# A four-layer graph network on one core: loading the sorted edge lists by chunk and laying the words out with masks and small matmuls

## The chip, the cores and the metric

The kernel runs on one NeuronCore of a Trainium2 chip. Its engines run side by side: PE (TensorE, matmuls), DVE (VectorE), ACT (ScalarE), POOL (GpSimd, which issues the indirect DMAs here) and SP (SyncE, which issues the plain ones). The metric is the time of one execution on the device in microseconds (us), as the median of several runs.

## The reference, cut to what matters

200,000 edges (src, dst), sorted by dst, join 6250 nodes of 128 features. Each of four layers normalises the nodes and adds up rows of the result over the edges:

```
h = relu(layernorm(x)); x = x + sage(h)        # L0: mean over edges of h[src], into dst
h = relu(layernorm(x)); x = x + rgcn(h)        # L1: sums of w_b(edge type) * h[src], b = 0, 1, into dst
h = relu(layernorm(x)); x = x + attention(h)   # L2: softmax over edges, rows k, v[dst], into src
h = relu(layernorm(x)); x = x + segment_sum(h[dst], src)   # L3
```

## The kernel before, in words

**Lists.** The kernel first ranks the edges on the chip by destination block and by source block (49 blocks of 128 nodes, `rank_phase`) and deals them into chunks of K = 16 edges of one block (`Dealer`, `Scatterer`). A tile is 128 edges = 8 chunks (CT), and all lists have 1616 tiles (TILES). `by_dst` holds 4 bf16 words an edge: source block, source place in the block, destination place + 1 and type. `by_src` holds 19 int32 words an edge: row of the destination, destination, minus place, 16 attributes. While the first layer sums, `Dealer` also deals the edges by source into `staged`. `mean_phase`, between the first and the second layer, fetches the chunks of `staged` by indirect DMA (POOL, 104 fetches, ring of FETCH = 6 buffers) and stores them to `by_src` (SP), while the other engines finish the layer.

**Sums.** `sum_deal_phase` (L0), `relation_phase` (L1) and `sum_phase` (L3) have the same form. A group is H = 4 tiles, there are QUADS = 404 groups, and a block of lists is 16 tiles = 4 groups (T16, 101 blocks). For each group POOL gathers four times 128 rows of `h_tab`, one indirect DMA per tile, into a ring of RING = 4 row buffers; DVE makes one-hots of each edge's place (`one_hot`: an iota kept in PSUM compared with the words in SBUF); PE multiplies one-hots and rows into PSUM; DVE adds each tile's result to the accumulator of its block. In L0, PE, DVE and ACT deal too; in L1, ACT scales the one-hots by relation weights, and DVE finds marks of guard edges.

**The part around the change.** Each block's words are loaded by SP so that edge p of a tile lies on partition p: `tiles_of` gives 128 x 16 pieces of 8 or 12 bytes (L0 and L3: 2048 pieces; L1: 2048 of `by_dst` and 2048 of `by_src`). In L0 and L1 DVE then works out the row number, block x 128 + place, in one SCALAR_TENSOR_TENSOR of 128x16 (`row_numbers` L1057, `prepare` L1455), two blocks ahead of its use; in L3 the words hold the row number. The order of all work is written out by hand: each engine has its own program, and counting semaphores (`summed`, `added`, `words_ready`, `indexed`) join them. All engines work in program order.

Of the kernel before, what the change touches and what calls it, by code (L numbers as in the profile page):

```python
# [50 lines left out]
T16 = 16  # L51
LN_EPS = 1e-5

# [96 lines left out]
def build(nc, x_in, src_in, dst_in, ea_in, et_in, wl_in, bl_in, wr_in, coeff_in, w1_in, hb_in, loop_in,  # L150
# [4 lines left out]
    staged = nc.dram_tensor("staged", (NOWHERE + P, K * WS), I32).ap()  # L155
# [3 lines left out]
    with ExitStack() as keep:  # L159
# [27 lines left out]
        lane = sb("lane", [P, 2], BF16)  # L187
        eps = sb("eps", [P, 1])
        trash = sb("trash", [P, RING])
        with ExitStack() as edges:  # L190
# [3 lines left out]
            with ExitStack() as others:  # L194
# [8 lines left out]
                                       shift, ends, rises, owner, chunk_no)  # L203
                done_with = deal_phase(nc, ranks_dst, shift, words_dst, place, trash, dealt_dst, sent_dst, done_with,
                                       ends, rises, owner, chunk_no, chunk_row)
            with ExitStack() as sums0:
                acc = sb("acc0", [P, NB, D + 1], F32, sums0)
                w_raw, bias0 = sb("w_raw", [P, 2, D], F32, sums0), sb("bias0", [P, D], F32, sums0)
                done_with = sum_deal_phase(nc, acc, place, blk_dst, by_dst, h_tab, ranks_src, words_src, ea_in, tmp, staged, sent_src, done_with,
                               x, bias0, w_raw, wl_in, bl_in, wr_in)  # L210
                mean_phase(nc, acc, x, h, tmp, moments, stat, ident, eps, w_raw, h_tab, words_src, chunk_row, staged, by_src, done_with)
        with ExitStack() as sums1:
# [5 lines left out]
            relation_phase(nc, acc, x, scan, place, minus, lane, ident, blk_dst, blk_src, by_dst, by_src, h_tab, coeff_in, of,  # L218
# [11 lines left out]
            sum_phase(nc, "l3", acc3, minus, blk_src, by_src, h_tab)  # L230
# [3 lines left out]
def rank_phase(nc, x_in, src_in, dst_in, et_in, x, h, tmp, moments, stat, ident, place, minus, before, lane,  # L234
               blk_dst, blk_src, ends_src, eps, trash, ranks_dst, ranks_src, words_dst, words_src, h_tab, by_dst, staged, first_done,
               shift, ends, rises, owner, chunk_no):
# [4 lines left out]
    with ExitStack() as own:  # L241
# [53 lines left out]
        ZD, ZS = TILES * WD, K * WS  # L295
# [4 lines left out]
        with nc.Block() as block:  # L300
# [16 lines left out]
            def _(pool):  # L317
# [30 lines left out]

                ch.link(nc.gpsimd.memset(lane_bits[:], 0))
# [17 lines left out]
            def _(dve):  # L367
# [7 lines left out]
                nc.vector.tensor_copy(lane[:], lane_bits[:].bitcast(F32))  # L375

# [181 lines left out]
def sum_phase(nc, tag, acc, place, blk, sorted_edges, table):  # L558
# [7 lines left out]
    with ExitStack() as own:  # L566
        sb = lambda name, shape, dt=F32: own.enter_context(nc.sbuf_tensor(f"{tag}_{name}", list(shape), dt))
        sem = lambda name: own.enter_context(nc.semaphore(f"{tag}_{name}"))
        words = [sb(f"words{b}", [P, T16, 3], I32) for b in range(3)]
# [6 lines left out]
        words_ready = [sem(f"words_ready{b}") for b in range(3)]  # L576
# [5 lines left out]
        with nc.Block() as block:  # L582
            @block.sync
            def _(sp):
                blocks = tiles_of(sorted_edges, T16)
                for k in range(TILES // T16):
                    if k >= 3:

                        sp.wait_ge(summed, pairs_of((k - 2) * Q16 - 1))
                    sp.dma_start(words[k % 3][:], blocks[k][:, :, 0:3]).then_inc(words_ready[k % 3], 16)  # L590

            @block.gpsimd
            def _(pool):
                for q in range(QUADS):
# [4 lines left out]
                    if at == 0:  # L599
                        pool.wait_ge(words_ready[k % 3], 16 * (k // 3 + 1))  # L600
                    pool.nop(nofuse=True)
                    for j in range(H):
                        pool.indirect_dma_start(rows[b][:, j, :], None, table,  # L603
                                                bass.IndirectOffsetOnAxis(ap=words[k % 3][:, at + j, 0:1], axis=0)
# [47 lines left out]
class Dealer:  # L652
# [87 lines left out]
    def carried_out(self, r):  # L740
        return self.out[r][:, :, self.ints:]
# [1365 lines left out]
```

## Time and profile before

| | |
|---|---|
| median of 3 runs | 9930.88 us (9929.9 to 9936.93) |
| the profiled execution's own time | 9929.7 us |
| its span, first to last instruction | 9928.0 us |
| busy | POOL 6760.4, DVE 6458.4, PE 5948.8, PE weight loads 4421.2, ACT 2679.2 us |
| first to last gather | L0 1265.1 to 3284.2, L1 3469.1 to 5489.4, L2 5696.0 to 7773.6, L3 7876.2 to 9892.2 us |

The span begins at 0 with ranking and dealing. A group of the profile puts together the instructions of one line; its row gives the count, busy time and mean, then the idle time of the engine just before them and what ended it. "issue" is idle time in which the engine waited for nothing that the profile shows.

### The profile page before, as it was taken

To read this page: it belongs to the slowest core of one execution; us is meant where nothing else is said; L and a number is where in the kernel's file an instruction comes from. 1 tells how busy PE (TensorE), PEld (TensorE's weight loads), DVE (VectorE), ACT (ScalarE), POOL (GpSimd) and SP (SyncE) were. 2 spreads that over 40 slices of the span, in tenths; PEclk is the share of its full clock that TensorE was granted. 3 is DMA by queue.
4 is the path that set the end of the run, shared out by engine and by line. 5 is a ranking of instruction groups with operands and counts; after the bars stand their busy time and mean duration, and the time that the engine had idled before them with its cause. 6 is when DMAs were issued, how large, how long until landed. Compare 5 with 4: busy or idle time off the path is not lost. (4 is left out here: it accounts for less than half of the span.)

```text
span 9928.0 us, 111907 instructions
## 1 busy us (share of the span) xinstructions
PE 5948.8 (60%) x29027; PEld 4421.2 (45%) x29027; DVE 6458.4 (65%) x14870; ACT 2679.2 (27%) x8519; POOL 6760.4 (68%) x7099
## 2 busy tenths in 40 slices
PE   8844477777887366665566566666666344444443
PEld 2223355555555244444444455555555233333333
DVE  7799978888887366666666576666666633333333
ACT  0023311111111044444444155555555200000000
POOL 0045577777777677777777577777777577777776
PEclk6555599999999577777777799999999655555555
DMA  1000033333333733333333344444444322222224
GB/s 30 0 21 10 10 86 93 90 92 92 92 92 90 159 54 55 55 55 55 55 55 54 64 109 112 111 111 112 111 111 112 60 54 54 54 54 54 54 54 60
DMA packets 1413627, 706.78 MB, mean 71 GB/s; under 512 B 1170036, under 2 KB 1273944, under 8 KB 1412872
## 3 DMA queue, kind: packets, MB, share of 16 engines
q0 software_dynamic: 254160, 559.07, 22.5%
q1 hardware_dynamic: 1158840, 140.57, 10.0%
q8 instruction: 245, 4.01, 0.2%
q14 instruction: 382, 3.13, 0.1%
HBM read 595.05 MB, written 104.05 MB: 70 GB/s over the span
## 5 line engine op out<-in xcount | busy, mean ns | idle before, releaser
L1828 POOL DMA_INDIRECT l_kv<-kv_tab,l_words x1616 | 1574.1, 974 | 504.8 <-issue 463.8
L603 POOL DMA_INDIRECT l_rows<-h_tab,l_words x1616 | 1524.7, 944 | 517.1 <-issue 414.8
L1425 POOL DMA_INDIRECT l_rows<-h_tab,l_index x1616 | 1529.0, 946 | 507.5 <-issue 456.8
L1042 POOL DMA_INDIRECT l_rows<-h_tab,l_index x1616 | 1527.9, 945 | 506.6 <-issue 460.5
L646 PE MATMUL l_sums<-l_onehot,l_rows 128*128 128x128 f32 x3232 | 827.2, 438 | 1294.7 <-issue 1100.4
L1560 PE MATMUL l_sums<-l_weighted,l_rows 128*128 128x256 f32 x3232 | 1182.6, 530 | 650.7 <-issue 525.2
L646 PEld LDWEIGHTS l_sums<-l_onehot,l_rows 128*128 128x128 f32 x3232 | 720.0, 328 | 1402.0 <-issue 1277.9
L634 DVE TENSOR_TENSOR acc<-acc,l_sums 128x128 f32 x1616 | 463.7, 287 | 1324.9 <-PE l_sums L646 1118.9
L1439 ACT ACTIVATE l_weighted<-l_onehot,l_weights 128x128 f32<-128x128 bf16 x3232 | 987.6, 388 | 1107.8 <-DVE l_onehot L554 1038.4
L1560 PEld LDWEIGHTS l_sums<-l_weighted,l_rows 128*128 128x128 f32 x3232 | 813.9, 264 | 820.1 <-issue 551.1
L1487 DVE TENSOR_TENSOR acc<-acc,l_sums 128x256 f32 x1616 | 678.5, 420 | 674.8 <-PE l_sums L1560 523.0
L853 POOL DMA_INDIRECT dealt_dst<-dst_out,dst_rows x391 | 378.8, 969 | 859.0 <-ACT dst_rows L847 764.2
L759 PE MATMUL src_sums<-tmp 128*128 128x288 f32 x3128 | 880.2, 426 | 61.8 <-DVE tmp L736 60.9
L1958 PE MATMUL l_ps_q<-qtab,h 128*128 x3232 | 660.0, 348 | 313.0 <-ACT h L1848 313.0
L1099 DVE TENSOR_TENSOR acc<-acc,l_sums 128x129 f32 x1616 | 465.7, 288 | 422.5 <-PE l_sums L1117 214.8
L1958 PEld LDWEIGHTS l_ps_q<-qtab,h 128*128 128x128 f32 x3232 | 537.4, 194 | 409.2 <-issue 409.2
L1117 PE MATMUL l_sums<-l_rows,l_onehot 128*128 128x129 f32 x3232 | 471.0, 290 | 393.8 <-issue 390.7
L1951 PE MATMUL l_ps_s<-h 128*128 128x132 f32 x3232 | 481.2, 293 | 349.7 <-DVE h L1926 349.1
L1913 DVE TENSOR_TENSOR h<-l_ps_q,l_kv 128x512 f32<-128x512 f32 x404 | 279.3, 691 | 624.0 <-DMA l_kv<-kv_tab,l_words 606.6
L759 PEld LDWEIGHTS src_sums<-tmp 128*128 128x128 f32 x3128 | 574.6, 194 | 223.1 <-issue 73.3
L1117 PEld LDWEIGHTS l_sums<-l_rows,l_onehot 128*128 128x128 f32 x3232 | 408.9, 197 | 551.8 <-issue 538.3
L1951 PEld LDWEIGHTS l_ps_s<-h 128*128 128x128 f32 x3232 | 406.4, 194 | 463.3 <-DVE h L1926 462.9
(339 smaller groups left out, 10249.8 us busy)
## 6 DMA issues: line engine op xcount, KB each, us to landing
staged<-tmp SPq DMA_DIRECT2D x391, 152.0 KB
l_rows<-h_tab,l_index POOLq DMA_INDIRECT x3232
l_kv<-kv_tab,l_words POOLq DMA_INDIRECT x1616
l_rows<-h_tab,l_words POOLq DMA_INDIRECT x1616, 2.5
l_words<-by_src SPq DMA_DIRECT2D x404, 38.0 KB
by_src<-words_src SPq DMA_DIRECT2D x96, 152.0 KB, 3.3
l_attr<-in_edge_attr SPq DMA_DIRECT2D x44, 272.0 KB, 4.8
h_tab<-h SPq DMA_DIRECT2D x21, 448.0 KB, 3.0
```

The lines of the kernel that those rows point to most:

```text
L603: pool.indirect_dma_start(rows[b][:, j, :], None, table, bass.IndirectOffsetOnAxis(ap=words[k % 3][:, at + j, 0:1], axis=0)).then_inc(rows ...
L646: done = nc.tensor.matmul(sums[q % SUMS][:, j, 0:P], rows[b][:, j, :], onehot[b][:, j, :], start=True, stop=True)
L759: last = nc.tensor.matmul(sums, self.onehot[m][:, at + c, :], self.filled[m][:, at + c, :].rearrange("p (k w) -> p k w", k=K), start=(c == ...
L1042: pool.indirect_dma_start(rows[b][:, j, 0:D], None, table, bass.IndirectOffsetOnAxis(ap=index[q // Q16 % WORDS][:, q % Q16 * H + j, :], ax ...
L1117: done = nc.tensor.matmul(sums[q % 2][:, j, 0:cols], onehot[b][:, j, :], rows[b][:, j, :], start=True, stop=True)
L1425: pool.indirect_dma_start(rows[b][:, j, :], None, h_tab, bass.IndirectOffsetOnAxis(ap=index[q // Q16 % WORDS][:, q % Q16 * H + j, :], axis ...
L1439: done = nc.scalar.activation(weighted[b][:, j, k, :], onehot[b][:, j, :], ACT.Copy, scale=weights[q // Q16 % WORDS][:, q % Q16 * H + j, k ...
L1487: nc.vector.tensor_tensor(a, a, sums[q % 2][:, j:j + 1, :], ALU.add).then_inc(added, 1)
L1560: done = nc.tensor.matmul(sums[q % 2][:, j, :], rows[b][:, j, :], weighted[b][:, j].rearrange("p b n -> p (b n)"), start=True, stop=True)
L1828: pool.indirect_dma_start(kv[s][:, e, :], None, kv_tab, bass.IndirectOffsetOnAxis(ap=words[s][:, e, 0:1], axis=0)).then_inc(kv_ready[b], 16)
L1951: nc.tensor.matmul(ps_s[:, e, 0:C], onehot[s][:, q * Q + e, :], msg[q][:, e, :], start=True, stop=True).then_inc(summed, 1)
L1958: last = nc.tensor.matmul(ps_q[q][:, e, 0:QW], turned[q][:, e, :], qtab[:, bass.ds(blocks[e], 1), :].rearrange("p a c -> p (a c)"), start= ...
```

## The change

The lists are loaded by chunk: partition c gets the 16 edges of chunk c, whole, so a block of 16 tiles is 128 pieces of 128 bytes. The words of an edge then stand on the wrong partition. Two steps lay them out: DVE copies each word eight times over the free axis and multiplies by `fits[p, c] = (p mod 8 == c)` (`Fold.masked`), and PE multiplies the result, as weights, by `tile[p, t] = (p div 8 == t)` (`find`), which gives [edge in tile, tile] in PSUM; for the row number two matmuls add block x 128 and place. ACT (L0, L3) or DVE (L1) copies it out. For the source side a new table `marks` holds just the first two words of each edge of `by_src` as f32, which `Dealer` writes beside the rows in `staged` (one more ACT copy per deal, rows of 1344 bytes instead of 1216) and `mean_phase` stores on with a second DMA. The attention still loads `by_src` as before. L3 gets four word buffers instead of three.

```diff
+    def masked(self, nc, out, raw, words, lo, hi, fits):
+        size = [P, hi - lo, CT, K]
+        of = raw.rearrange("p (s w) -> p w s", w=words)[:, lo:hi, :].unsqueeze(2).to_broadcast(size)
+        return nc.vector.tensor_tensor(out.rearrange("p w (c s) -> p w c s", c=CT), of,
+                                       fits[:].unsqueeze(1).unsqueeze(3).to_broadcast(size), ALU.mult)
+def chunks_of(table):
+    return table.rearrange("(g c k) w -> g c (k w)", c=P, k=K)
...
 sum_deal_phase (L0), DVE
-                    nc.vector.scalar_tensor_tensor(index[k % WORDS][:], words[k % WORDS][:, :, 0:1], float(P), words[k % WORDS][:, :, 1:2],
-                                                   ALU.mult, ALU.add).then_inc(indexed, 1)
+                    fold.masked(nc, masked[k % 2][:], words[k % WORDS][:], WD, 0, 3, fold.fits16).then_inc(masking, 1)
 PE
+                def find(k, g):
+                    pe.wait_ge(masking, k + 1)
+                    pe.wait_ge(indexed, k)
+                    if g:
+                        pe.wait_ge(deal.move_kept, g)
+                    part = lambda w: masked[k % 2][:, w, :]
+                    nc.tensor.matmul(found[:, 0:T16], part(0), fold.tiles16[:], start=True, stop=False)
+                    nc.tensor.matmul(found[:, 0:T16], part(1), fold.tile16[:], start=False, stop=True)
+                    nc.tensor.matmul(found[:, T16:2 * T16], part(2), fold.tile16[:], start=True, stop=True).then_inc(found_ready, 1)
+                    pe.wait_ge(indexed, k + 1)
 ACT
+                def take(k):
+                    act.wait_ge(found_ready, k + 1)
+                    if k >= WORDS:
+                        act.wait_ge(summed, pairs_of((k - WORDS + 1) * Q16 - 1))
+                    nc.scalar.activation(index[k % WORDS][:], found[:, 0:T16].unsqueeze(2), ACT.Copy)
+                    nc.scalar.activation(where[k % WORDS][:], found[:, T16:2 * T16].unsqueeze(2), ACT.Copy).then_inc(indexed, 1)
...
 mean_phase, SP
-                    sp.dma_start(lists[k % CT, m * P:m * P + n], fetched[k % FETCH][0:n]).then_inc(fetch_stored[k % FETCH], 16)
+                    sp.dma_start(lists[k % CT, m * P:m * P + n], fetched[k % FETCH][0:n, PLANE:]).then_inc(fetch_stored[k % FETCH], 16)
+                    sp.dma_start(planes[k % CT, m * P:m * P + n], fetched[k % FETCH][0:n, 0:PLANE].bitcast(F32)).then_inc(fetch_stored[k % FETCH], 16)
...
 relation_phase (L1), DVE
+                def mask(k):
+                    b = k % WORDS
+                    dve.wait_ge(dready[b], 16 * (k // WORDS + 1))
+                    dve.wait_ge(sready[b], 16 * (k // WORDS + 1))
+                    dve.wait_ge(found_ready, k)
+                    fold.masked(nc, masked[:], words[b][:], WD, 0, WD, fold.fits16)
+                    fold.masked(nc, masked_s[:], pairs[b][:], 2, 1, 2, fold.fits).then_inc(masking, 1)
-                    nc.vector.scalar_tensor_tensor(index[b][:], words[b][:, :, 0:1], float(P), words[b][:, :, 1:2],
-                                                   ALU.mult, ALU.add).then_inc(indexed, 1)
+                    nc.vector.tensor_copy(index[b][:], unfolded[:, 0:1, :].rearrange("p a t -> p t a")).then_inc(indexed, 1)
+                    nc.vector.tensor_copy(where[b][:], unfolded[:, 1:4, :]).then_inc(taken, 1)
...
-                prepare(0)
-                prepare(1)
+                mask(0)
+                for k in range(2):
+                    mask(k + 1)
+                    prepare(k)
...
-                    if q % Q16 == 0 and q + 2 * Q16 < QUADS:
+                    if q % Q16 == 0 and q + 3 * Q16 < QUADS:
+                        mask(q // Q16 + 3)
+                    if q % Q16 == 2 and q + 2 * Q16 < QUADS:
                         prepare(q // Q16 + 2)
```

What stands where in the programs, first on DVE in L0 at the start of every fourth group, between the additions of one group and the one-hots and deals of the next (`l_words` are the loaded words, `fits` the mask). Before:

```order
L1099 TENSOR_TENSOR acc<-acc,l_sums 128x129
L1099 ISA
L1099 TENSOR_TENSOR acc<-acc,l_sums 128x129
L1057 SCALAR_TENSOR_TENSOR l_index<-l_words 128x16
L554 TENSOR_TENSOR l_onehot<-src_table,l_words 128x512
```

and in the changed kernel:

```order
L1192 TENSOR_TENSOR acc<-acc,l_sums 128x129
L1192 ISA
L1192 TENSOR_TENSOR acc<-acc,l_sums 128x129
L72 TENSOR_TENSOR l_masked<-l_words,fits 128x384
L590 TENSOR_TENSOR l_onehot<-src_table,l_where 128x512
```

An operation on 384 columns of two tensors in SBUF stands where one on 16 columns stood; the index itself is now written by ACT.

Second, DVE at the start of L1, from the clearing of the accumulator to the first one-hots. Before:

```order
L1503 MEMSET acc 128x12544
L1505 COPY l_table<-l_coeff 128x16
L1506 COPY l_table<-place 128x128
L1507 COPY l_table<-minus 128x128
L1455 SCALAR_TENSOR_TENSOR l_index<-l_words 128x16
L1457 TENSOR_TENSOR l_is_rel<-l_table,l_words 128x128
L1460 TENSOR_TENSOR l_products<-l_is_rel,l_table 128x256
L1464 TENSOR_REDUCE l_weights<-l_products 128x32
```

and in the changed kernel:

```order
L1625 MEMSET acc 128x12544
L1627 COPY l_table<-l_coeff 128x16
L1628 COPY l_table<-place 128x128
L1629 COPY l_table<-minus 128x128
L72 TENSOR_TENSOR l_masked<-l_words,fits 128x512
L72 TENSOR_TENSOR l_masked_s<-l_pairs,fits 128x128
L72 TENSOR_TENSOR l_masked<-l_words,fits 128x512
L72 TENSOR_TENSOR l_masked_s<-l_pairs,fits 128x128
L1578 CAST l_index<-l_unfolded 128x16
L1579 COPY l_where<-l_unfolded 128x48
L1581 TENSOR_TENSOR l_is_rel<-l_table,l_where 128x128
```

Two pairs of masks, and PE's matmuls between them, now stand ahead of the first row numbers (`l_index`).

Third, SP in `mean_phase`, where each fetched set of chunks is stored. Before there was one store for each, here the last ones, of 80 partitions:

```order
L1159 DMA by_src<-words_src 128x304 x15
L1163 DMA h_tab<-h 128x7x128
L1159 DMA by_src<-words_src 128x304 x6
L1159 DMA by_src<-words_src 80x304 x8
L1166 DMA h_tab<-h 128x7x128 x2
```

and in the changed kernel the two kinds alternate:

```order
L1269 DMA by_src<-words_src 128x304
L1270 DMA marks<-words_src 128x32
L1269 DMA by_src<-words_src 128x304
L1270 DMA marks<-words_src 128x32
L1269 DMA by_src<-words_src 128x304
```

Each fetch has two issues in SP's queue now.

## Rows read from the trace of the kernel before

**Rows 1.** The groups of POOL's gathers by line.

```profile
L1828 POOL DMA_INDIRECT l_kv<-kv_tab,l_words x1616 | 1574.1, 974 | 504.8 <-issue 463.8 <-DMA l_words<-by_src 41.1
L1425 POOL DMA_INDIRECT l_rows<-h_tab,l_index x1616 | 1529.0, 946 | 507.5 <-issue 456.8 <-PE l_sums L1560 35.3 <-DVE l_index L1455 15.3
L1042 POOL DMA_INDIRECT l_rows<-h_tab,l_index x1616 | 1527.9, 945 | 506.6 <-issue 460.5 <-PE l_sums L1117 31.7 <-DVE l_index L1057 14.4
L603 POOL DMA_INDIRECT l_rows<-h_tab,l_words x1616 | 1524.7, 944 | 517.1 <-issue 414.8 <-PE l_sums L646 77.4 <-DMA l_words<-by_src 24.9
L1177 POOL DMA_INDIRECT words_src<-staged,chunk_row x104 | 100.3, 964 | 58.0 <-issue 22.8 <-POOLq L994 17.6 <-DMA by_src<-words_src 17.5
```

**Rows 2.** One line's gathers: ns min/median/max, first and last start.

```profile
L1042 POOL DMA_INDIRECT l_rows<-h_tab,l_index x1616: 940/944/1794, 1265.1 to 3284.2; - x180
L603 POOL DMA_INDIRECT l_rows<-h_tab,l_words x1616: 940/944/962, 7876.2 to 9892.2; - x180
```

**Rows 3.** Busy time by stretch: PE, PEld, DVE, ACT, POOL (instructions), PEclk, DMA share, GB/s.

```profile
2000.00:2500.00 500.00, 394.45 (x1902) 290.26 (x1901) 407.18 (x903) 76.24 (x300) 378.10 (x400) 0.99 0.39 91
```

**Rows 4.** Timeline of L0 at two additions of the bias: start us, length us, instruction.

```profile
1989.32 1.09 DVE L1103 TENSOR_TENSOR x<-x,bias 128x896 f32<-128x896 f32 x1
1989.43 1.79 POOL L1042 DMA_INDIRECT l_rows<-h_tab,l_index  x1 [0.30 <-issue]
...
2469.34 1.09 DVE L1103 TENSOR_TENSOR x<-x,bias 128x896 f32<-128x896 f32 x1
2470.01 1.24 POOL L1042 DMA_INDIRECT l_rows<-h_tab,l_index  x1 [0.31 <-issue]
```

**Rows 5.** Timeline of the attention.

```profile
6184.09 0.94 POOL L1828 DMA_INDIRECT l_kv<-kv_tab,l_words  x1 [0.30 <-issue]
...
6184.77 0.69 DVE L1926 TENSOR_TENSOR h<-l_kv,h 128x512 f32<-128x512 f32 x1
...
6189.94 0.69 DVE L1926 TENSOR_TENSOR h<-l_kv,h 128x512 f32<-128x512 f32 x1
6190.33 1.12 POOL L1828 DMA_INDIRECT l_kv<-kv_tab,l_words  x1 [0.30 <-issue]
```

**Rows 6.** Groups of L0 by form: DVE operations of other widths.

```profile
L736 DVE TENSOR_TENSOR tmp<-src_table,words_src 128x128 f32<-128x128 f32 x391 | 108.6, 278 | 0.0
...
L714 DVE TENSOR_TENSOR src_table<-src_table,slot_src 128x256 f32<-128x256 f32 x97 | 40.9, 422 | 0.0
...
L719 DVE TENSOR_TENSOR src_left<-src_table,open_src 64x384 bf16<-64x384 f32 x1 | 0.5, 537 | 0.0
```

**Rows 7.** Timeline of L0 around one index operation.

```profile
2209.91 0.17 DVE L1057 SCALAR_TENSOR_TENSOR l_index<-l_words 128x16 int32<-128x16 bf16 x1
2209.99 0.94 POOL L1042 DMA_INDIRECT l_rows<-h_tab,l_index  x1 [0.31 <-issue]
...
2211.41 1.13 PE L1117 MATMUL l_sums<-l_rows,l_onehot 128*128 128x129 f32 x8 [0.16 <-issue]
```

**Rows 8.** The chunk fetches and their stores: lengths, landing times, and one busy stretch.

```profile
L1177 POOL DMA_INDIRECT words_src<-staged,chunk_row x104: 892/946/1725, 3302.8 to 3442.6; - x104
...
DMA to landing us min/median/max: 2.8/3.9/5.4
...
DMA to landing us min/median/max: 1.8/3.3/5.5
...
3342.00:3362.00 20.00, 7.05 (x42) 6.86 (x42) 12.43 (x46) 4.10 (x6) 14.66 (x15) 0.77 0.87 251
```

**Rows 9.** Timeline of the start of L1.

```profile
3454.66 5.75 PE L1539 MATMUL l_sums<-tmp,l_ones 1*128 1x404 f32 x8 [68.73 <-DVE tmp L1502]
...
3468.12 0.17 DVE L1455 SCALAR_TENSOR_TENSOR l_index<-l_words 128x16 int32<-128x16 bf16 x1
```

**Rows 10.** L3: the first gather, and the landing times of its list loads.

```profile
7876.17 0.96 POOL L603 DMA_INDIRECT l_rows<-h_tab,l_words  x1 [24.86 <-DMA l_words<-by_src]
...
DMA to landing us min/median/max: 2.7/2.9/4.7
```

More of the change, by code:

```diff
@@ L187, in build @@
         lane = sb("lane", [P, 2], BF16)
+        fold = Fold(sb)
         eps = sb("eps", [P, 1])
@@ L229, in build @@
                 beta_phase(nc, att, skip, zs, x, h, qtab[:, :, 0:D], moments, stat, eps, of.wz[:], h_tab)
-            sum_phase(nc, "l3", acc3, minus, blk_src, by_src, h_tab)
+            sum_phase(nc, "l3", acc3, minus, blk_src, marks, fold, h_tab)
             final_phase(nc, acc3, x, ident, out)
@@ L568, in sum_phase @@
         sem = lambda name: own.enter_context(nc.semaphore(f"{tag}_{name}"))
-        words = [sb(f"words{b}", [P, T16, 3], I32) for b in range(3)]
+        WORDS = 4
+        pairs = [sb(f"pairs{b}", [P, PLANE]) for b in range(WORDS)]
+        masked = sb("masked", [P, 2, P])
+        index, where = [sb(f"index{b}", [P, T16, 1], I32) for b in range(WORDS)], [sb(f"where{b}", [P, T16, 1]) for b in range(WORDS)]
+        found = own.enter_context(nc.psum_tensor(f"{tag}_found", [P, 2, T16], F32))
         rows = [sb(f"rows{b}", [P, H, D]) for b in range(RING)]
@@ L613, in one_hots @@
                     if at == 0:
[L614 to L615 removed]
+                        dve.wait_ge(indexed, k + 1)
+                    one_hot(nc, onehot[q % RING][:], iota[:], where[k % WORDS][:, at:at + H, :], H).then_inc(oh_ready, 1)
+                def mask(k):
+                    dve.wait_ge(words_ready[k % WORDS], 16 * (k // WORDS + 1))
+                    if k:
+                        dve.wait_ge(found_ready, k)
+                    fold.masked(nc, masked[:], pairs[k % WORDS][:], 2, 0, 2, fold.fits).then_inc(masking, 1)
+                for k in range(3):
+                    mask(k)
                 nc.vector.memset(acc[:], 0.0).then_inc(cleared, 1)
@@ L637, in _, with find @@
             def _(pe):
+                def find(k):
+                    pe.wait_ge(masking, k + 1)
+                    if k:
+                        pe.wait_ge(indexed, k)
+                    for w in range(2):
+                        last = nc.tensor.matmul(found[:, w, :], masked[:, w, :], fold.tile[:], start=True, stop=True)
+                    last.then_inc(found_ready, 1)
+                for k in range(3):
+                    find(k)
                 pe.wait_ge(cleared, 1)
@@ L1339, in vector_multiply, with relation_phase @@
         nc.vector.tensor_copy(self.bqs[:, D:D + QE], ps[:, QE:2 * QE]).then_inc(self.done, 1)
-def relation_phase(nc, acc, x, scan, place, minus, lane, ident, blk_dst, blk_src, by_dst, by_src, h_tab, coeff_in, of, weights_in):
+def relation_phase(nc, acc, x, scan, place, minus, lane, ident, blk_dst, blk_src, by_dst, marks, fold, h_tab, coeff_in, of, weights_in):
     H, AHEAD, WORDS = G // 2, 2, 4
```

165 lines of the change are left out of this document (113 added, 52 removed).

## The prediction

> **What bounds the kernel now.** Read the groups of POOL's instructions by line first [rows 1]. Four stages issue 1616 gathers each (one 128-row indirect DMA per tile): the sum of the first layer (L1042), of the second (L1425), the attention (L1828) and the last sum (L603). Everywhere a gather keeps POOL 0.944 us and is followed by 0.30 us that the view calls "issue". First and last start of a stage [rows 2] give the pace: (3284.2 - 1265.1) / 1615 = 1.2502 us in the first sum, (9892.2 - 7876.2) / 1615 = 1.2483 us in the last. Then the engines over a stretch of the first sum [rows 3]: in 500 us POOL issues 400 gathers, while PE is busy 394 and DVE 407 us. DVE is close to full but does not set the pace: POOL's idle time before L1042 is 506.6 us over 1616 gathers, 0.31 each, and its 31.7 us "for PE's sums" are part of that same fixed gap [rows 1]. So POOL's serial stream of 1.248 us per gather sets all three stages that are changed, and a load of the lists lies beside it. Whatever shortens only a load gives nothing there; whatever holds POOL costs its full length.
>
> The three paces can be accounted for. The last sum has 1.2483 and no gather above 0.96 us. The first has a mean of 945 ns and a longest of 1794 ns. The timeline shows why [rows 4]: at 1989.32 DVE starts x<-x,bias, whose two inputs both lie in SBUF, for 1.09 us, and the gather that starts at 1989.43 takes 1.79 us instead of 0.94; at 2469.34 it is the same with 1.24. In both, the end of DVE's operation minus the gather's start minus 0.13 us is the excess: 0.98 - 0.13 = 0.85, and 0.42 - 0.13 = 0.29 (measured 0.30). So POOL needs something 0.13 us after its start, and waits for it till DVE's end, when DVE holds both of its SBUF inputs at that instant. All seven such operations of the stage fit: this rule gives 3.03 us, and the seven gathers beside them exceed 0.944 by 3.03 together. The attention has one operation of this kind in each group of four tiles (h<-l_kv,h, 0.69 us): at 6189.94, gather at 6190.33, 1.12 us [rows 5]. The rule applied to all 404 of them gives 49 us; the group's busy time less 1616 x 0.944 is 1574.1 - 1525.5 = 48.6 us [rows 1], part of it one long gather at the stage's start. DVE's operations with one input in PSUM (the one-hots against an iota kept in PSUM, the additions from sums) stand beside gathers of 0.94 us and cost nothing.
>
> **The change, part by part.**
>
> *The masks in the steady state: the largest term.* Every 16 tiles (20 us) DVE now multiplies the loaded words by `fits`: both in SBUF, so it is exactly the kind that holds POOL. The order rows show it where one index operation of 128x16 stood (0.17 us, [rows 7]). Lengths by the nearest rows [rows 5, 6]: first sum 128x384, 0.54; second 128x512 and 128x128, 0.68 and 0.28, of which the second starts 0.08 before the first ends (so do neighbours of DVE all over the timeline), 0.88 together; last sum 128x256, 0.42. If gathers fell at random, an operation of length d would hit with d/1.25 and cost d/2: d²/2.5 is 0.117, 0.31 and 0.071, by 101 blocks 12 + 31 + 7 = 50 us. That is the upper bound. But DVE follows the landing of the rows, so its place in POOL's beat isn't random. I took the 99 starts of the index operation in the first sum (one pair in [rows 7]: DVE 2209.91, gather 2209.99, critical instant 0.21 later) and the 100 of the second, and put the masks there: most instants lie 0.7 to 0.85 us after the start. That gives 5.3 us for 0.54 (21 hits), 13.5 us for 0.88 (67 hits), and 1.3 us in the last sum (before every fourth one-hot; 5 hits). The lower bound is nothing. Sum 20 us less 0.5 for the index operations that go. The second sum's term is the delicate one: with 0.68 it would be 4.7, with 0.96 it would be 19.4.
>
> The Trainium skill (SBUF — State Buffer, "Who interferes with whom") says that a VectorE instruction with two SBUF inputs contends with a GpSimd instruction that reads SBUF, and that whichever starts first has the pair for its whole length. The trace agrees on the kind and differs on the whole length: h<-l_kv,h started at 6184.77 in the middle of a gather and wasn't delayed (0.69 us). Taken literally (POOL is blocked only if the mask starts in the 0.30 gap, 24% of the time, and then for nearly the mask's length) the rate term would be about 0.24 x 101 x (0.4 + 0.73 + 0.27) = 34 us instead of 20.
>
> *Everything else of the steady state is covered.* First sum, per 20 us: DVE +0.37 on some 16.3 busy, PE three small matmuls and a wait for ScalarE's two copies (about 0.2 each, as other operations of 16 columns; 1 us together with the handing over) on 15.8, ScalarE three small copies on 3. In the second, DVE gets about 1.1 us more (masks 0.96, copies 0.34, less 0.17). The ring has four buffers of four tiles. PE takes the group that was gathered before 2209.99 at 2211.41 and is done at 2212.5 [rows 7]; POOL comes back to its buffer after three more groups of 5 us, at 2225. So PE or DVE may be 12 us late before POOL waits. If that cover were gone, a quad of more than 5.0 us would cost its excess 404 times.
>
> *The chunk fetch between the two layers.* 104 fetches, each stored to by_src by SP. POOL waits here for stores: 17.5 us [rows 1]; the pace is (3442.6 - 3302.8) / 103 = 1.357 us, not 1.248 [rows 8]. The ring has six buffers, 6 x 1.25 = 7.5 us; fetch to landing is 3.9 and store to landing 3.3, 7.2 together, so it is on the edge. The change makes a row 1344 B instead of 1216 and adds a second store (128 B pieces) for each in SP's queue. The 16 DMA engines are busy 0.87 of the time [rows 8], against 0.39 in the sum [rows 3]. Every 1 us more in the loop costs 104 / 6 = 17 us. The marks store starts one issue behind the first; alone it should land sooner (even a load of 2048 small pieces lands in 2.9, [rows 10]), so it arrives hardly after the big one. I take +0.35 us in the loop, 6 us; bounds +1 (cover holds) and +25 (the queues saturate). This stage is on the path: the second sum's h_tab stores wait in SP's queue behind it.
>
> *Starts.* First sum: the index operation (0.17) ahead of the first gather becomes mask (0.54), three matmuls and two copies: about +1.3. Second [rows 9]: mask pair 0.88, five matmuls (0.8 at the low clock), the next mask pair (0.88) ahead of the copies, so +2.5. There the block-number matmuls (5.75 us, under DVE's memset before) now stand behind the third `find` in PE's queue, so PE's first sums slip from 3477 to about 3485; POOL needs them at 3491: covered with 2 to 3 us to spare. Last sum [rows 10]: the first gather waited for a load of 2048 pieces, which took 4.7 us, the longest of the 101; 128 pieces may land in 2 (an estimate: below the shortest here, 2.7), and the chain of mask, matmuls and copies takes 1.7 back: -1. Constants and four small DVE operations at the very start: +1.5. Together +4.3.
>
> **Sum**: 19.5 + 6 + 4.3 = 30 us on the profiled execution's 9929.7 us (span 9928.0), which lies 1.2 us under the median of the three runs, 9930.88. Forecast 9960.
>
> **The rivals.**
> *The masks miss the gathers* (new waits move DVE's beat, or strided bf16 inputs don't hold POOL). For: the last sum's instants lie at 0.8 to 0.9 us, well after a 0.42 us mask. Against: 1.09 and 0.69 us operations held POOL in two stages. Then 6 + 4.3 = 10: 9940, range 9933 to 9949. Chance 0.21.
> *The masks hit at random and the fetch saturates*: 50 + 25 + 5 = 80: 10010, range 9985 to 10015. For: DMA engines at 0.87. Chance 0.17.
> *Faster*: the loads' pieces cost the gathers something. 1.16 million packets of SP's queue take 10.0% of the 16 engines over the span, 13.7 ns each, so 2048 pieces take 1.75 us of all engines; four such loads per 20 us in 101 blocks would be 707 us if engines were the bound. Against: gathers take 0.944 us and gaps 0.30 alike with 2048 pieces a block, with 4096 and in the attention with few, and the engines are busy 0.39 [rows 3]. It decides only if a gather's pace falls by over 0.01 us (0.01 x 4848 = 48 us, less 30): then 9910. Chance 0.04.
>
> **How the numbers follow.** Likeliest: masks hit as the phases say, +18 to +55, chance 0.58. A measurement of this kernel can tell 0.2%, 20 us. Faster 0.04; same: the first rival and the lowest part of the likeliest, 0.21 + 0.04 = 0.25; slower 0.71. The range leaves out the bottom of the missing-mask case and the top of the random one: 9937 to 9995.
>
> **What would show it.** Gathers of the second sum with a mean near 954 ns (946 now) and some 60 above 0.97 us, each beside a mask; first sum near 948; last sum 944 to 945. A fetch stage of about 146 us. First gathers 1 to 3 us later in both layers, a little earlier in the last sum. It would be wrong if the gathers' means stay as they are (10 us), if POOL waits for PE's sums for more than its gap (then DVE or PE became the bound), or if the fetch stage grows by over 20.

## The result, and the profile after

| | before | changed |
|---|---|---|
| median of 8 runs each, side by side | 9931.38 us | 10172.33 us (10164.09 to 10174.67) |
| ratio | | 1.0241, 95% interval 1.0229 to 1.0252 |
| profiled execution, its span | 9929.7, 9928.0 us | 10173.23, 10171.5 us |
| first to last gather: L0 | 2019.2 us | 2235.9 us |
| from there to the first chunk fetch | 18.6 | 20.2 |
| chunk fetches | 139.7 | 151.4 |
| from there to the first gather of L1 | 26.5 | 29.1 |
| L1 | 2020.3 | 2026.4 |
| L2, with both gaps around it | 2386.8 | 2389.4 |
| L3 | 2016.0 | 2016.8 |

It is 2.4% slower, 241 us, where 30 were forecast and 9937 to 9995 was the range. Of the 243.5 us between the two spans, 216.7 lie in the first layer's sum alone. The other entries add up to 25.4, and the first gather starts 1.3 later.

The groups of POOL's gathers by line, in the changed kernel (L1122 is the first sum, L1538 the second, L1968 the attention, L653 the last sum, L1288 the chunk fetch; compare [rows 1]):

```profile
L1968 POOL DMA_INDIRECT l_kv<-kv_tab,l_words x1616 | 1576.8, 976 | 505.0 <-issue 467.4 <-DMA l_words<-by_src 37.6
L1538 POOL DMA_INDIRECT l_rows<-h_tab,l_index x1616 | 1535.3, 950 | 510.0 <-issue 455.2 <-PE l_sums L1700 36.9 <-DVE l_index L1578 17.9
L1122 POOL DMA_INDIRECT l_rows<-h_tab,l_index x1616 | 1529.6, 947 | 722.6 <-issue 452.2 <-PE l_sums L1226 255.1 <-ACT l_where L1134 15.4
L653 POOL DMA_INDIRECT l_rows<-h_tab,l_index x1616 | 1525.7, 944 | 516.2 <-issue 413.1 <-PE l_sums L719 78.9 <-ACT l_where L640 24.2
...
L1288 POOL DMA_INDIRECT words_src<-staged,chunk_row x104 | 101.1, 972 | 70.5 <-DMA marks<-words_src 30.2 <-issue 21.0 <-POOLq L1074 19.2
```

The gathers themselves hardly grew: busy 1527.9 to 1529.6 us in the first sum. The new time is the idle time before them, 506.6 to 722.6, and its releaser is "PE l_sums": POOL waits for a free row buffer. The stretch of [rows 3] shows the same, and that no engine is full:

```profile
2000.00:2500.00 500.00, 384.59 (x1760) 298.27 (x1759) 371.93 (x811) 81.90 (x402) 340.92 (x361) 0.88 0.31 85
```

361 gathers instead of 400; PE, DVE and POOL all less busy than before, and PE's granted clock 0.88 instead of 0.99. When everything gets less busy and the time gets longer, engines wait for each other in turn. The list of PE's waits names the link (waited for: us in total, times, longest):

```profile
PE l_sums L719 <- issue: 923.5, 383, 4.8
PE src_moves L1209 <- DVE l_masked L72: 422.2, 100, 17.2
...
PE l_found L705 <- DVE l_masked L72: 225.4, 101, 85.6
```

L1209 is the first matmul of `find` in the first sum. In 99 of its 100 waits for DVE's mask it waits (422.2 - 17.2) / 99 = 4.1 us. (L705 is the same in the last sum: 1.4 us each beside one wait of 85.6 at its start. PE has no dealing to do there, and POOL's waits stay as they were.) The timeline of one such place, the start of a fourth group (start us, length us, instruction, idle time before):

```profile
2250.52 0.72 DVE L1192 TENSOR_TENSOR acc<-acc,l_sums 128x129 f32 x2 [0.21 <-DVE acc L1192]
...
2251.15 0.55 DVE L72 TENSOR_TENSOR l_masked<-l_words,fits 128x384 bf16<-128x384 bf16 x1
...
2251.76 0.18 PE L1209 MATMUL src_moves<-fold_tiles,l_masked 128*128 128x16 bf16 x1 [3.99 <-DVE l_masked L72]
...
2252.11 0.18 ACT L1134 ACTIVATE l_where<-src_moves 128x16 f32<-128x16 f32 x1
...
2252.35 0.28 PE L829 MATMUL src_moves<-src_next,src_left 64*128 64x128 bf16 x1 [0.35 <-ACT l_where L1134]
...
2252.56 3.77 PE L836 MATMUL src_sums<-tmp 128*128 128x288 f32 x8
...
2256.66 1.06 PE L1226 MATMUL l_sums<-l_rows,l_onehot 128*128 128x129 f32 x8
...
2257.41 0.72 DVE L1192 TENSOR_TENSOR acc<-acc,l_sums 128x129 f32 x2 [3.18 <-PE l_sums L1226]
...
2257.80 1.97 PE L836 MATMUL src_sums<-tmp 128*128 128x288 f32 x7
...
2258.49 0.94 POOL L1122 DMA_INDIRECT l_rows<-h_tab,l_index  x1 [1.92 <-PE l_sums L1226]
```

Read it as a chain. DVE's order is: add the sums of the group before, then the mask. PE's order is: `find`, which needs that mask, then the dealing matmuls L829 and L836, then the sums. So PE stands still for 4 us until DVE has added; only at 2252.35 can it deal, 1.11 us after the last add has ended (mask, three matmuls, two copies of ACT). L836 then takes 3.77 us where it takes about 2.2 in other groups (the view of the next group ends after seven of its eight): PE's clock fell after the pause. The granted clock is the column behind POOL's in these stretches, before the pause, in `find`, in L836, behind it, and in the next groups:

```profile
2247.00:2251.70 4.70, 0.78 (x7) 0.58 (x6) 4.20 (x11) 0.49 (x3) 3.65 (x4) 1.00 0.37 92
2251.70:2252.50 0.80, 0.39 (x4) 0.24 (x4) 0.80 (x3) 0.26 (x2) 0.63 (x1) 0.91 0.24 72
2252.50:2255.50 3.00, 3.00 (x7) 2.18 (x7) 1.73 (x3) 0.28 (x1) 2.21 (x3) 0.50 0.17 46
2255.50:2256.60 1.10, 1.10 (x5) 0.84 (x4) 0.00 (x0) 0.00 (x0) 0.95 (x1) 0.88 0.21 60
...
2262.00:2268.00 6.00, 5.63 (x28) 4.45 (x28) 5.15 (x13) 0.85 (x4) 4.56 (x5) 1.00 0.83 206
```

0.50 is the lower of the two levels, 1.2 GHz, and it comes just when PE has to catch up. DVE has meanwhile finished its one-hots and products and waits 3.18 us for PE's sums; POOL waits 1.92 us for a buffer. Before, PE's dealing ran beside DVE's adds (L759 there is L836 here, L1099 is L1192):

```profile
2208.37 0.70 DVE L1099 TENSOR_TENSOR acc<-acc,l_sums 128x129 f32 x2
2208.59 2.18 PE L759 MATMUL src_sums<-tmp 128*128 128x288 f32 x8 [0.89 <-DVE tmp L736]
2209.28 0.72 DVE L1099 TENSOR_TENSOR acc<-acc,l_sums 128x129 f32 x2 [0.21 <-DVE acc L1099]
```

Now in every fourth group the two take turns. By the stage's time, four groups take 2235.9 / 101 = 22.1 us, and POOL's sixteen gathers only 20.0.

The block shown is no exception. There are 97 such groups in which PE deals (each fourth one, from the fifth of the stage on). Before, the eight dealing matmuls run beside additions in all 97, for 0.91 us on average; in the changed kernel in none. There they take 4.00 us on average, at a granted clock of 0.54, against 2.25 us before and 2.19 in the changed kernel's other groups. From the first of these groups to the last a block lasts 22.3 us, 2.3 more than POOL's 20.0, and the slower matmuls are 1.8 of it. So at the full clock the same turn-taking would make some 20.5 us. That is an estimate from these numbers: no run kept the clock up.

### The profile page after: what moved, and what is told of

Read it like the earlier page. It is cut to its first block and busy times, and to the rows that moved or that the text cites. A ratio compares the mean times of both kernels' runs of the same rounds, so it can differ in the third digit from the quotient of the medians.

```text
span 10171.5 us, 116542 instructions
## 1 busy us (share of the span) xinstructions
PE 6210.9 (61%) x30340; PEld 4707.3 (46%) x30340; DVE 6619.5 (65%) x15278; ACT 2770.1 (27%) x9314; POOL 6773.3 (67%) x7102
## 3 DMA queue, kind: packets, MB, share of 16 engines
q1 hardware_dynamic: 397752, 147.82, 5.9%
## 5 line engine op out<-in xcount | busy, mean ns | idle before, releaser
L1122 POOL DMA_INDIRECT l_rows<-h_tab,l_index x1616 | 1529.6, 947 | 722.6 <-issue 452.2
L1968 POOL DMA_INDIRECT l_kv<-kv_tab,l_words x1616 | 1576.8, 976 | 505.0 <-issue 467.4
L1538 POOL DMA_INDIRECT l_rows<-h_tab,l_index x1616 | 1535.3, 950 | 510.0 <-issue 455.2
L653 POOL DMA_INDIRECT l_rows<-h_tab,l_index x1616 | 1525.7, 944 | 516.2 <-issue 413.1
L1700 PE MATMUL l_sums<-l_weighted,l_rows 128*128 128x256 f32 x3232 | 1161.4, 522 | 632.6 <-issue 416.1
L836 PE MATMUL src_sums<-tmp 128*128 128x288 f32 x3128 | 1033.3, 482 | 58.0 <-DVE tmp L810 57.8
L1192 DVE TENSOR_TENSOR acc<-acc,l_sums 128x129 f32 x1616 | 464.1, 287 | 616.9 <-PE l_sums L1226 410.7
L836 PEld LDWEIGHTS src_sums<-tmp 128*128 128x128 f32 x3128 | 664.3, 223 | 272.6 <-issue 79.0
L639 ACT ACTIVATE l_index<-l_found 128x16 int32<-128x16 f32 x101 | 18.6, 184 | 1925.7 <-PE l_found L705 1925.7
L1998 ACT ACTIVATE h<-place,l_words 128x128 f32<-128x128 f32 x1616 | 510.2, 386 | 99.1 <-DVE qtab L2029 95.8
```

The source lines that it names most:

```text
L653: pool.indirect_dma_start(rows[b][:, j, :], None, table, bass.IndirectOffsetOnAxis(ap=index[k % WORDS][:, at + j, :], axis=0)).then_inc(ro ...
L836: last = nc.tensor.matmul(sums, self.onehot[m][:, at + c, :], self.filled[m][:, at + c, :].rearrange("p (k w) -> p k w", k=K), start=(c == ...
L1122: pool.indirect_dma_start(rows[b][:, j, 0:D], None, table, bass.IndirectOffsetOnAxis(ap=index[q // Q16 % WORDS][:, q % Q16 * H + j, :], ax ...
L1538: pool.indirect_dma_start(rows[b][:, j, :], None, h_tab, bass.IndirectOffsetOnAxis(ap=index[q // Q16 % WORDS][:, q % Q16 * H + j, :], axis ...
L1700: done = nc.tensor.matmul(sums[q % 2][:, j, :], rows[b][:, j, :], weighted[b][:, j].rearrange("p b n -> p (b n)"), start=True, stop=True)
L1968: pool.indirect_dma_start(kv[s][:, e, :], None, kv_tab, bass.IndirectOffsetOnAxis(ap=words[s][:, e, 0:1], axis=0)).then_inc(kv_ready[b], 16)
```

## The experiments

Each ratio is to the kernel before, on the same chip. The first four kernels ran beside a before of 9941.11 us (24 runs), the last four beside one of 9926.13 us (28 runs). The changed kernel itself was timed only beside the 9931.38 above, so compare ratios and the lengths of stages, not times across these sets.

**Finding one group later.** The changed kernel, with PE's `find` and ACT's copies in the first sum placed in group q%4==1 instead of 0; the mask stays where it is.

```diff
-                    if q % Q16 == 0 and q + 2 * Q16 < QUADS:
+                    if q % Q16 == 1 and q // Q16 + 2 < TILES // T16:
```

> The changed kernel with one thing moved: in the first layer's sum, PE's three small matmuls for block k+2 and ScalarE's two copies of them stand one group later (at the second group of a block instead of the first). No work is left out. Theory A (order): find waits at the head of PE's group for a mask that DVE issues only after the additions of the group before, so PE's dealing matmuls no longer run beside those additions; with find one group later the mask is long done, the first sum goes back from 2236 us between first and last gather to about 2022, and the whole to 9950 to 9965. Theory B (work): the added mask, matmuls and copies make DVE, PE and ScalarE together slower than POOL; then the stage stays above 2150 us and the whole above 10080. Theory C (POOL held by the masks): the stage stays too, with gathers of the same mean.

Measured: 9967.73 us, ratio 1.0027 (1.0016 to 1.0037). The first sum takes 2022.7 us, its gathers wait 49.4 us for PE's sums (255.1 in the changed kernel), and the stretch is that of the kernel before again:

```profile
2000.00:2500.00 500.00, 401.85 (x1973) 299.91 (x1973) 414.34 (x902) 91.56 (x450) 378.39 (x400) 0.98 0.33 94
```

All masks, matmuls and copies are still there. In all 97 groups the dealing runs beside additions (0.91 us). In this profile the place of the matmuls and copies cost 2235.9 - 2022.7 = 213 us, and their work at most a few: the stage took 2019.2 before. The whole came out 3 us above the range expected.

**The wait alone.** The kernel before, with nothing of the change but a wait of the same kind: at the start of every fourth group PE waits until DVE has added the group before.

```diff
+                    if q % Q16 == 0 and q:
+                        pe.wait_ge(added, q * H)
```

> The kernel before with one wait added and nothing else: in the first layer's sum, at the head of every fourth group, PE waits until DVE has added up the group before. Theory A: this alone, without any mask, matmul or copy, slows the stage by most of what the change did: +100 to +220 us, PE waits about 3 us each time and its clock falls below 0.99. It is somewhat cheaper than the change, whose wait ends 0.55 us (the mask) later and is followed by a round to ScalarE of 0.4 us. Theory B and C: no work is added, so 0 to +10 us.

Measured: 9992.34 us, ratio 1.005 (1.0035 to 1.0066); first sum 2075.4 us. The same picture, milder:

```profile
2220.16 0.23 PE L752 MATMUL src_moves<-src_next,src_left 64*128 64x128 bf16 x1 [3.52 <-DVE acc L1099]
2220.32 3.26 PE L759 MATMUL src_sums<-tmp 128*128 128x288 f32 x8
...
2225.28 0.72 DVE L1099 TENSOR_TENSOR acc<-acc,l_sums 128x129 f32 x2 [2.54 <-PE l_sums L1119]
```

The size expected was too high: 56 us in the stage and 51 in the whole, not 100 or more. The wait alone ends the overlap of dealing and additions in all 97 groups and makes 2075.4 / 101 = 20.55 us for four groups, just over POOL's 20.0, so only its last half microsecond is seen. The slower clock belongs to it: the dealing matmuls take 3.61 us on average, 1.4 more than in the other groups. Without these 1.4 us a block would fit under 20.0, again by estimate.

In the changed kernel the step from DVE's last add to PE's first dealing matmul is 1.19 us on average over the 97 groups instead of 0.06, and L836 takes 4.00 instead of 3.61: 1.13 + 0.39 = 1.52 more. By the stages it is (2235.9 - 2075.4) / 101 = 1.59. Since POOL already waits, all of it is seen: 160 us. So the excess has two parts, 56 for the wait and 160 for the round trip and the still slower matmuls on top of it; no kernel has one of the latter two without the other.

**The first sum as before.** The changed kernel, but its first sum loads by edge and works out the index as before (2048 pieces a block; no mask, `find` or copies there).

```diff
-                blocks = chunks_of(sorted_edges)
+                blocks = tiles_of(sorted_edges, T16)
...
-                    fold.masked(nc, masked[k % 2][:], words[k % WORDS][:], WD, 0, 3, fold.fits16).then_inc(masking, 1)
+                    nc.vector.scalar_tensor_tensor(index[k % WORDS][:], words[k % WORDS][:, :, 0:1], float(P), words[k % WORDS][:, :, 1:2],
+                                                   ALU.mult, ALU.add).then_inc(indexed, 1)
```

> The changed kernel with the first layer's sum as it was before (2048 pieces a block, index by DVE), while the table of marks, its stores, the second layer and the last sum stay as changed. It measures what the change costs outside the first sum. Theory A: 9950 to 9960 (+20 to +29 us: fetch between the layers +12, second sum +6, starts and barriers the rest), the stage of the first sum 2019 to 2021 us. If the third copy of ScalarE per deal or the wider store rows slowed the first sum (part of theory B), the stage would be above 2040.

Measured: 9960.95 us, ratio 1.0021 (1.0011 to 1.003), 1 us above the range expected; the first sum takes 2023.5 us. Everything of the change outside the first sum costs about 20 us (9960.95 - 9941.11), and the first sum with `find` in a good place costs only some 7 more (9967.73 - 9960.95; the intervals overlap).

**The mask table in PSUM.** The kernel with finding one group later, and `fits` kept in PSUM in all three sums, so that a mask has only one input in SBUF.

```diff
+                nc.vector.tensor_copy(deal.fits, fold.fits[:])
-                    fold.masked(nc, masked[k % 2][:], words[k % WORDS][:], WD, 0, 3, fold.fits16).then_inc(masking, 1)
+                    fold.masked(nc, masked[k % 2][:], words[k % WORDS][:], WD, 0, 3, deal.fits).then_inc(masking, 1)
```

> As the first kernel of this call (find one group later), and in all three sums the mask operand fits lies in PSUM instead of SBUF, so that DVE's masks have one input in SBUF. No work is left out (one small copy more per sum). If a DVE operation with two SBUF inputs is what holds POOL, the gathers' means fall back (second sum from 950 to 946 ns, first and last to 945 and 944), and the whole lies 7 to 10 us under the first kernel. If the masks' waits or length did it, the means stay.

Measured: 9956.38 us, ratio 1.0014 (1.0005 to 1.0023), 11 us under the one with the table in SBUF; the intervals overlap, so the gathers have to decide. In the second sum 9 of them are longer than the median by more than 0.03 us (45 with the table in SBUF), and their excess falls from 10.0 to 4.9 us, near the 4.4 of the kernel before. No mask is beside any of the 9. In this sum 82 gathers start while a mask runs, and none is longer than the median by more than 0.002 us; with the table in SBUF 87 do, and they are 5.4 us longer together. So the masks did hold POOL, as forecast, and a table in PSUM ends it. (The mean did not fall to the 946 ns expected but to 949: the median gather of this execution took 947 ns, not 944.)

**The mask one group earlier.** The changed kernel with `find` at the head of the group as it was, and DVE's mask moved before the adds of group q%4==3.

```diff
-                    if q % Q16 == 0 and q + 2 * Q16 < QUADS:
-                        row_numbers(q // Q16 + 2)
...
+                    if q % Q16 == 3 and q // Q16 + 3 < TILES // T16:
+                        row_numbers(q // Q16 + 3)
```

> The changed kernel with one edit: in the first sum DVE makes the mask of block k+2 one group earlier, ahead of the adds of the group q%4==3, instead of ahead of those of q%4==0. PE's matmuls that find the words stay where they were, ahead of the dealing matmuls of the group q%4==0. Theory A (PE stands at the head of the group and waits for a mask that DVE can only issue after the adds of the group before, so that dealing and adding take turns): the mask is there when PE comes, PE no longer idles 3 to 4 us once in four groups, POOL's waits for PE go, the first sum falls from 2235.8 us to 2020 to 2030, and the whole to about 9960 (9945 to 9975), 0.1% to 0.4% above the kernel before. Rival B (the engine time of the finding work itself, or the round trip PE to ACT to PE at the head of the group, is what lengthens the period): the round trip stays in this kernel, so the first sum stays above 2130 us and the whole above 10060.

Measured: 9955.29 us, ratio 1.0029 (1.0018 to 1.0041), first sum 2027.7 us. The round trip through ACT is still ahead of the dealing, and costs nothing now. PE's waits for the mask halve, from 422.2 to 195.6 us:

```profile
PE src_moves L1210 <- DVE l_masked L72: 195.6, 96, 17.2
```

I had expected them to vanish, and they did not. But a mask ahead of the adds is ready before them, and the dealing L836 (2256.22) runs beside DVE's second pair of adds (2256.27) again, in all 97 groups (0.57 us on average):

```profile
2254.88 0.54 DVE L72 TENSOR_TENSOR l_masked<-l_words,fits 128x384 bf16<-128x384 bf16 x1
2255.35 0.71 DVE L1193 TENSOR_TENSOR acc<-acc,l_sums 128x129 f32 x2
...
2256.22 2.21 PE L836 MATMUL src_sums<-tmp 128*128 128x288 f32 x8
2256.27 0.72 DVE L1193 TENSOR_TENSOR acc<-acc,l_sums 128x129 f32 x2 [0.21 <-DVE acc L1193]
```

**Finding behind the dealing.** The changed kernel with `find` and the copies in the same group q%4==0, but behind that group's dealing matmuls and copies.

```diff
-                    if q % Q16 == 0 and q + 2 * Q16 < QUADS:
-                        find(q // Q16 + 2, min(q, DEALS - 1))
...
+                    if q % Q16 == 0 and q + 2 * Q16 < QUADS:
+                        find(q // Q16 + 2, min(q + 1, DEALS - 1))
```

> The changed kernel with one edit: in the first sum the finding matmuls stay in the same group q%4==0, but PE issues them behind that group's dealing matmuls instead of ahead of them, and ACT takes their result behind its own copies of that group. The masks stay where they are on DVE, and the block is found just as early. Theory A (place in PE's queue): the dealing matmuls run beside DVE's adds again, and the wait for the mask falls behind them. PE then waits for the mask after the dealing of the group instead of before it, where the sums of that group also have to be waited for. First sum 2020 to 2040 us, the whole 9950 to 9985. Rival B (what counts is that mask, finding and copying are packed into one group in four, wherever in it they stand): the first sum stays above 2150 us and the whole above 10080.

Measured: 9952.21 us, ratio 1.0025 (1.0015 to 1.0036), first sum 2022.0 us. The same group, the same work, eleven matmuls later in PE's queue:

```profile
2253.75 3.46 PE L836 MATMUL src_sums<-tmp 128*128 128x288 f32 x8
...
2253.96 0.72 DVE L1192 TENSOR_TENSOR acc<-acc,l_sums 128x129 f32 x2 [0.21 <-DVE acc L1192]
2254.60 0.55 DVE L72 TENSOR_TENSOR l_masked<-l_words,fits 128x384 bf16<-128x384 bf16 x1
...
2257.53 0.17 PE L1209 MATMUL src_moves<-fold_tiles,l_masked 128*128 128x16 bf16 x1
...
2258.51 1.16 PE L1226 MATMUL l_sums<-l_rows,l_onehot 128*128 128x129 f32 x8 [0.76 <-ACT l_where L1134]
```

In this block L836 is slow (3.46 us at a granted clock of 0.63), and POOL is not late. Such blocks (over 3 us) are 20 of the 97 here and 66 of the 97 in the kernel with the mask earlier, whose shown block with 2.21 us is one of the fast ones. Neither kernel loses time in the stage: a slow matmul alone is not enough, it must stand in line with the adds. With this the rival "packed into one group in four" falls.

**A longer ring for the chunk fetches**, in the kernel before, and in the changed kernel with both repairs (finding later, tables in PSUM):

```diff
-        FETCH = 6
+        FETCH = 9
```

> The kernel before with one edit: the ring of row buffers in the fetch stage between the first and the second sum has 9 slots instead of 6. Its 104 gathers now take 139.8 us, 1.344 us each, while POOL's own 0.97 us and 0.30 us of issue would be 1.27 us each, 132 us in all. Theory (POOL waits for a slot whose stores have not landed): the stage falls to 130 to 134 us and the whole by 6 to 9 us, ratio 0.9991 to 0.9994. Rival (the DMA queues are full in the stage, and more slots only make the queue longer): no change, 139 to 141 us.

> The changed kernel with three edits: finding placed one group later in the first sum, the table of the words' places in PSUM in all three sums (both as in the kernel that gave 9956), and the fetch stage's ring of row buffers at 9 slots instead of 6. With 6 slots that stage takes 151 us. Theory (the stage is held by slots whose stores have not landed, since each gather's words now come in small pieces): 132 to 137 us, the whole 14 to 19 us below the kernel with 6 slots, so 9937 to 9943, level with the kernel before or a little under it (ratio 0.9995 to 1.0002). Rival (the many small pieces fill the DMA queues in the stage): it stays at 148 to 152 us and the ratio at 1.0012 to 1.0016.

Measured: before with nine, 9919.49 us, ratio 0.9993 (0.9984 to 1.0002), fetch stage 130.2 us (139.7). Changed and repaired with nine, 9923.92 us, ratio 0.9998 (0.9989 to 1.0007), fetch stage 132.9 us (150.9 with six). The ratio lies in the range expected (0.9995 to 1.0002), the time below its 9937 to 9943, as the kernel before was faster in this set. POOL's row of the latter against L1288 above:

```profile
L1292 POOL DMA_INDIRECT words_src<-staged,chunk_row x104 | 101.5, 976 | 50.7 <-issue 30.8 <-POOLq L1077 18.4 <-DMA marks<-words_src 1.5
```

The waits for the marks store go from 30.2 us (32.3 with six in the repaired kernel) to 1.5. The stage was held by the time until both stores of a slot land, and not by full DMA engines: over the stage they were busy 0.87 in the changed kernel, and with nine slots 0.95. That leaves them little more to give. The repaired change is level with the kernel before; against the kernel before with the same ring it has no gain (9923.92 and 9919.49), and no kernel tried was measurably faster than before.

## Why the prediction was wrong, point by point

*What bounds the kernel: right.* POOL's 1.25 us per gather set the pace in every kernel here where PE didn't stand in front of it, and the loads gave nothing back: SP's queue went to 397,752 packets and 5.9% of the DMA engines from 1.16 million and 10.0%, with gathers of 0.944 us as before.

*"Everything else of the steady state is covered": the step that failed.* It compared sums of busy time with 20 us and measured POOL's distance to its buffer, 12 us. Neither speaks of order. The cover belonged to a pipeline in which PE's dealing overlaps DVE's adds; the change put at the head of PE's program something that only DVE's program, behind the adds, could supply. That is a loop through DVE and PE of its own, 22.1 us long, and a distance of 12 us in the buffers is used up after some six blocks at 2.1 us each. The text even had the price ("a quad of more than 5.0 us would cost its excess 404 times") and put no chance on it: 0.535 x 404 = 216. The order rows in front of the prediction showed the mask between additions and one-hots on DVE; PE's rows, with `find` ahead of the dealing, were not set beside them. Moving either end of the link (finding later, finding behind the dealing, mask earlier) brought the overlap back and removed the excess, and the wait alone, with no other part of the change, ended the overlap and made 56 us of it. The sum also took PE's work at the full clock: it had no term for the 1.8 us that the dealing matmuls lose per block at the lower one.

*The masks hold POOL: right mechanism, mis-sized.* Forecast 5.3 + 13.5 + 1.3. By the excess of long gathers over the median, first sum (in the kernel that finds later) 6.7 against 3.1 before, second 9.7 against 4.4, last 0.2 against 0: 3.6 + 5.3 + 0.2 = 9.1 us. Two things made the second sum's 13.5 into 5.3. The masks' real places give 10.0 by my rule, the beat of DVE having moved. And the rule's instant was wrong. Four places of the second sum in the changed kernel:

```profile
4993.83 0.69 DVE L72 TENSOR_TENSOR l_masked<-l_words,fits 128x512 bf16<-128x512 bf16 x1
4993.89 1.45 POOL L1538 DMA_INDIRECT l_rows<-h_tab,l_index  x1 [0.30 <-issue]
...
4833.26 0.77 DVE L72 TENSOR_TENSOR l_masked<-l_words,fits 128x512 bf16<-128x512 bf16 x1
4833.31 0.94 POOL L1538 DMA_INDIRECT l_rows<-h_tab,l_index  x1 [0.30 <-issue]
...
3830.21 0.95 POOL L1538 DMA_INDIRECT l_rows<-h_tab,l_index  x1 [0.31 <-issue]
3830.27 0.69 DVE L72 TENSOR_TENSOR l_masked<-l_words,fits 128x512 bf16<-128x512 bf16 x1
...
3951.95 0.69 DVE L72 TENSOR_TENSOR l_masked<-l_words,fits 128x512 bf16<-128x512 bf16 x1
3952.41 1.05 POOL L1538 DMA_INDIRECT l_rows<-h_tab,l_index  x1 [0.30 <-issue]
```

A mask that starts 0.06 us ahead of the gather holds it (1.45); one that starts 0.05 ahead does not, and is itself 0.08 longer (0.77); one that starts 0.06 after does nothing (0.95). A held gather's excess is DVE's end minus the gather's start minus 0.13, as I had it (4993.89: 0.50 worked out, 0.51 measured; 3952.41: 0.10 and 0.11). But who holds whom is settled at the gather's start, and not 0.13 later. Over all masks and bias additions of this sum, the rule with 0.13 gives 13.8 us; counting only operations that began before the gather, it gives 9.5, and only those that began 0.055 before it, 8.5; these gathers measured 9.0. The second mask of a pair doesn't prolong a hold by the first: at 3952.41 POOL got in at the end of the first. It does hold gathers of its own, those before which it began by 0.03 us or more.

The seven additions that the rule was fitted to all began before their gathers, where the two instants can't be told apart. The trace of the kernel before could have told. In the attention the rule's 49 us were set against 48.6 measured; but one gather, the one called long in the prediction (6.66 us), holds 5.7 of these, and the gathers that the rule picks out are only 40.8 us longer. And in the second sum of that kernel an addition that the rule prices at 0.99 us costs nothing, as it starts 0.03 after the gather:

```profile
3956.83 0.94 POOL L1425 DMA_INDIRECT l_rows<-h_tab,l_index  x1 [0.30 <-issue]
3956.86 1.09 DVE L1490 TENSOR_TENSOR x<-x,w_bias 128x896 f32<-128x896 f32 x1
```

The Trainium skill (SBUF — State Buffer, "Who interferes with whom") says that the order of issue decides which of the two blocks. These rows agree, with the order counted at the gather's start. They still show no hold of DVE for a gather's whole length: DVE lost 0.08 us at 4833.26 and nothing at 3830.27.

*The chunk fetch: direction right, size 11.7 for 6.* Median fetch to landing is 4.0 us, as before (3.9), and the engines' share over the whole stage 0.87 (0.83 before); what grew is the time until a slot's second store has landed, which I had called hardly later than the first. It is now the releaser of 34 of 104 fetches. Saturation, the upper bound, did not happen.

*Starts: the total right, in part by luck.* 1.3 (first sum) + 1.6 (to the first fetch) + 2.6 (second sum) - 1.1 (last sum) = 4.4 for 4.3. The second sum and the last came as forecast (2.5 and -1). But for the first gather the forecast had 1.3 for the chain and 1.5 for the constants, and both together measured 1.3; and it had no term for the stretch from the last gather to the first fetch, which grew by 1.6.

*The sum.* With the failed step repaired, the change measured +27 us (ratio 1.0027, 16 to 37) for a forecast of +30; the other two repairs measured +29 (mask earlier) and +26 (finding behind the dealing). That the rest comes out right is luck: it hides two errors of opposite sign, masks too dear and fetch too cheap.

## What to carry to other kernels

When a change puts a new dependence between two engines that run in program order, write down what stands directly ahead of the producer and directly behind the consumer, and ask which overlap that ends; a sum of busy times, however far under the period, doesn't answer it. In a pipeline with one engine as the bound, put such a step behind the other work of its group or ask for its input a group earlier: both cost nothing here that could be told from noise, and the same step at the head of the queue cost 213 us.

## What the runs showed of the hardware that I had not expected

Which of the two is held, a DVE operation with two SBUF inputs or an indirect DMA of POOL, is settled at the gather's start, within about 0.05 us either way (4993.89, 4833.31 and 3830.21 above), and the loser waits. With one input in PSUM the same mask does not hold POOL: none of the 82 gathers of the second sum that started while a mask ran was longer.

A gather's length is not quite the same in every execution: its median in a stage was 944 ns in the profiled run of the kernel before and 947 in that of the kernel with the wait alone, in lines that the edit didn't touch too. 3 ns on 6464 gathers are 19 us, 0.2% of the time; a difference of this size between two single profiles says nothing. It is also of the size by which the profiled execution of the kernel that finds later (9950.88 us, median gather 944 ns) lies under its median of 9967.73, though no profile shows the other executions. This is why the stages above are compared by waits and not by their lengths to the last microsecond.

PE's matmuls after a pause: the same eight matmuls of 128x288 took 3.77 us after some 4 us of idle time, at a granted clock of 0.50, and 2.2 us in the other groups, at 1.00. On average over the 97 groups it was 4.00 us at 0.54 in the changed kernel, 3.61 at 0.60 with the wait alone, and 2.25 at 0.98 before. A wait at the head of PE's queue can thus cost twice here, its own length and the slower matmuls behind it.
